# DVE's queue set by a table of slots, statistics of the input taken at the front, and value copies on ACT, in an attention and mixture-of-experts layer

## The diff under test

Five things are changed. (1) The value copies (`p_v0`, `p_v1`) go from DVE to ACT. (2) DVE's order in a slot is: the maxima of the slot, then what `DVE_ORDER` lists, where "reads" are the uses of this slot, "sub" the subtraction, "heads" the normalising of heads (now in slot 1, before in slot 2 behind the subtraction), "search" the top-2 search of the router's logits (now in slot 3); in slot 7 `o2` is read before the subtraction and the router's logits after it. (3) The input's layer statistics are taken in four groups (batch 0, batch 1, batches 2 and 3, batches 4 to 7): three groups ahead of the loop, the last behind the second maxima of the first batch. They have tiles of their own for all batches. (4) POOL computes their coefficients for a whole group at a time, all ahead of its loop. (5) The input of all batches is loaded at the front. The computation is the same.

```diff
+LN1_GROUPS = [range(0, 1), range(1, 2), range(2, 4), range(4, 8)]
...
+DVE_ORDER = [("sub",), ("reads", "heads"), ("sub",), ("reads", "search"), ("sub", "reads"), ("reads",), ("sub", "reads"), ("o2", "sub", "f_router")]
+DVE_USES = ("rank", "visits", "g2", "g3", "d0", "d1", "f_out0", "f_out1", "f_router", "bias", "o0", "o1", "o2", "o3")
...
-DVE_USES = ("rank", "visits", "g2", "g3", "d0", "d1", "f_out0", "f_out1", "f_router", "bias", "p_v0", "p_v1", "o0", "o1", "o2", "o3")
...
             load_x(2)
+            load_x(3)
             load_ctx(2)
+            for b in range(4, B):
+                load_x(b)
...
-            load_x(3)
             spread_max(0, 1)
             for b in range(1, B):
-                if b + 3 < B:
-                    load_x(b + 3)
                 if b + 2 < B:
...
+            def coefficients(n, at, mv, var, rstd, shift, stats_sem, link, ready):
+
+                width = at.stop - at.start
+                pool.wait_ge(stats_sem, n + 1)
+                nc.gpsimd.tensor_tensor(var[:, at], mv[:, at, 1], eps_tile[:, 0:width], ALU.add).then_inc(link, 1)
+                pool.wait_ge(link, n * 3 + 1)
+                nc.gpsimd.tensor_tensor(rstd[:, at], var[:, at], minus_half[:, 0:width], ALU.pow).then_inc(link, 1)
+                pool.wait_ge(link, n * 3 + 2)
+                nc.gpsimd.tensor_tensor(var[:, at], mv[:, at, 0], rstd[:, at], ALU.mult).then_inc(link, 1)
+                pool.wait_ge(link, n * 3 + 3)
+                nc.gpsimd.tensor_tensor(shift[:, at], zeros[:, 0:width], var[:, at], ALU.subtract).then_inc(ready, 1)
+
+            def layernorm_1(n):
+
+                at = slice(LN1_GROUPS[n].start * ST, LN1_GROUPS[n].stop * ST)
+                coefficients(n, at, ln1_mv, ln1_var, ln1_rstd, ln1_shift, ln1_stats, ln1_link, ln1_coeff)
...
             layernorm_1(1)
+            for n in range(2, len(LN1_GROUPS)):
+                layernorm_1(n)
...
-                    if i == 4 and b + 3 < B:
-                        layernorm_1(b + 3)
...
+            def stats_1(n):
+
+                for b in LN1_GROUPS[n]:
+                    dve.wait_ge(x_in[b], 16)
+                    for t in range(b * ST, b * ST + ST):
+                        nc.vector.bn_stats(ln1_tiles[:, t, :], x1[:, t, :]).then_inc(ln1_bn, 1)
+                dve.wait_ge(ln1_bn, LN1_GROUPS[n].stop * ST)
                 nc.vector.memset(dve_carrier[:, :], 0.0)
-                for t in tiles:
-                    last = nc.vector.bn_aggr(ln_mv[:, ln, t % ST, :], ln_stats[:, ln, t % ST, :])
-                last.then_inc(done, 1)
-
-            def stats_1(b):
-
-                dve.wait_ge(x_in[b], 16)
-                if b > 0:
-                    dve.wait_ge(ln1_coeff, b)
-                stats(0, b, range(b * ST, b * ST + ST), ln1_bn, ln1_stats)
+                for b in LN1_GROUPS[n]:
+                    for t in range(b * ST, b * ST + ST):
+                        last = nc.vector.bn_aggr(ln1_mv[:, t, :], ln1_tiles[:, t, :])
+                last.then_inc(ln1_stats, 1)
...
-            stats_1(0)
-            stats_1(1)
+            for n in range(len(LN1_GROUPS) - 1):
+                stats_1(n)
             dve.wait_ge(set_up, 8)
             route = dve_route(dve)
             strict_order, largest, choose, place = route[0:4]
             for b in range(-1, B - 1):
                 for i in range(PAIR_SLOTS):
-                    if i == 0:
-                        misc_reads(b - 1, PAIR_SLOTS - 1)
-                    else:
-                        misc_reads(b, i - 1)
                     take_max(b + 1, FIRST_ORDER[i] if b < 0 else i)
                     if i % 4 == 3:
                         turn_max(b + 1, i // 4)
-                    if b >= 0 and i not in LESS_MAX_POOL:
-                        less_max(b, i)
-                    if i == 2 and b > 0:
-                        normalise_heads(b - 1)
-                    if i == 4 and b + 3 < B:
-                        stats_1(b + 3)
+                    for what in DVE_ORDER[i]:
+                        if what == "sub" and b >= 0 and i not in LESS_MAX_POOL:
+                            less_max(b, i)
+                        elif what == "reads":
+                            misc_reads(b, i)
+                        elif what == "heads" and b > 0:
+                            normalise_heads(b - 1)
+                        elif what == "search" and b >= 3:
+                            largest((b - 3) * ST, (b - 2) * ST)
+                        elif (what, b) in misc_at(b, i) or (what, b - 2) in misc_at(b, i):
+                            misc_read_of(what, b if what == "o2" else b - 2)
+                    if (b, i) == (-1, 1):
+                        stats_1(len(LN1_GROUPS) - 1)
                     if (b, i) == (2, 4):
                         strict_order()
-                    if b >= 3 and i == 2:
-                        largest((b - 3) * ST, (b - 2) * ST)
-            misc_reads(B - 2, PAIR_SLOTS - 1)
             largest((B - 4) * ST, SEGMENTS[1][0])
...
-                act.wait_ge(ln1_coeff, b + 1)
+                act.wait_ge(ln1_coeff, next(n for n, group in enumerate(LN1_GROUPS) if b in group) + 1)
                 if b >= 2:
                     made(act, "p_x", b - 2)
                 for t in range(ST):
-                    last = nc.scalar.activation(xn[:, b % 2, t, :], x1[:, b * ST + t, :], ACT.Identity, scale=ln_rstd[:, 0, t:t + 1],
-                                                bias=ln_shift[:, 0, t:t + 1])
+                    at = b * ST + t
+                    last = nc.scalar.activation(xn[:, b % 2, t, :], x1[:, at, :], ACT.Identity, scale=ln1_rstd[:, at:at + 1],
+                                                bias=ln1_shift[:, at:at + 1])
                 last.then_inc(xn_ready, 1)
...
+                elif name in ("p_v0", "p_v1"):
+                    nc.scalar.activation(v_one[:, b % 2, int(name[-1]), :, 0:HD], src[:, 0:D].rearrange("p (h n) -> p h n", h=H),
+                                         ACT.Copy).then_inc(misc_read[m], 1)
```

More of the change, by code:

```diff
@@ L182, in program @@
         row_number = sb("row_number", [P, 1])
-        minus_half = sb("minus_half", [P, ST])
-        eps_tile = sb("eps_tile", [P, ST])
-        zeros = sb("zeros", [P, 4 * ST])
+        minus_half = sb("minus_half", [P, NT])
+        eps_tile = sb("eps_tile", [P, NT])
+        zeros = sb("zeros", [P, NT])
         dve_carrier = sb("dve_carrier", [P, 1])
@@ L208, in program @@
         ctx_t = sb("ctx_t", [P, 3, KT, S])
[L209 to L213, removed]
+        ln1_tiles = sb("ln1_tiles", [P, NT, 6])
+        ln1_mv = sb("ln1_mv", [P, NT, 2])
+        ln1_var = sb("ln1_var", [P, NT])
+        ln1_rstd = sb("ln1_rstd", [P, NT])
+        ln1_shift = sb("ln1_shift", [P, NT])
+        ln_stats = sb("ln_stats", [P, ST, 6])
+        ln_mv = sb("ln_mv", [P, ST, 2])
+        ln_var = sb("ln_var", [P, ST])
+        ln_rstd = sb("ln_rstd", [P, ST])
+        ln_shift = sb("ln_shift", [P, ST])
         xn = sb("xn", [P, 2, ST, D])
@@ L831, in _ @@
             nc.gpsimd.memset(v_one[:, :, :, :, HD:HD + 1].rearrange("p a t h n -> p (a t h) n"), 1.0).then_inc(set_up, 1)
[L833 to L844, removed]
-                if b > 0:
-                    pool.wait_ge(xn_ready, b)
-                layernorm(0, b, ln1_stats, ln1_link, ln1_coeff)
+            def coefficients(n, at, mv, var, rstd, shift, stats_sem, link, ready):
[11 more added lines that the diff above has]
+                coefficients(n, at, ln1_mv, ln1_var, ln1_rstd, ln1_shift, ln1_stats, ln1_link, ln1_coeff)
             def layernorm_2(b):
@@ L853, in layernorm_2 @@
                     pool.wait_ge(h_ready, b)
-                layernorm(1, b, ln2_stats, ln2_link, ln2_coeff)
+                coefficients(b, slice(0, ST), ln_mv, ln_var, ln_rstd, ln_shift, ln2_stats, ln2_link, ln2_coeff)
             def mask_k(b):
@@ L917, in _ @@
         def _(dve):
-            def stats(ln, at, tiles, bn_done, done):
-                for t in tiles:
-                    nc.vector.bn_stats(ln_stats[:, ln, t % ST, :], x1[:, t, :]).then_inc(bn_done, 1)
-                dve.wait_ge(bn_done, at * ST + ST)
-                nc.vector.memset(dve_carrier[:, :], 0.0)
-                for t in tiles:
-                    last = nc.vector.bn_aggr(ln_mv[:, ln, t % ST, :], ln_stats[:, ln, t % ST, :])
-                last.then_inc(done, 1)
-            def stats_1(b):
-                dve.wait_ge(x_in[b], 16)
-                if b > 0:
-                    dve.wait_ge(ln1_coeff, b)
-                stats(0, b, range(b * ST, b * ST + ST), ln1_bn, ln1_stats)
+            def stats_1(n):
[4 more added lines that the diff above has]
+                dve.wait_ge(ln1_bn, LN1_GROUPS[n].stop * ST)
+                nc.vector.memset(dve_carrier[:, :], 0.0)
+                for b in LN1_GROUPS[n]:
+                    for t in range(b * ST, b * ST + ST):
```

(18 more changed lines are left out.)

## The computation

```python
def _layernorm(x, axis=-1, eps=1e-05):
    m = jnp.mean(x, axis=axis, keepdims=True)
    v = jnp.var(x, axis=axis, keepdims=True)
    return (x - m) / jnp.sqrt(v + eps)

def _L0_xattn_ref(query, key, value, Wq, bq, Wk, bk, Wv, bv, Wo, bo):
    Q = _split_heads(query @ Wq.T + bq)
    K = _split_heads(key @ Wk.T + bk)
    V = _split_heads(value @ Wv.T + bv)
    Qf = jnp.fft.fft(Q, axis=-1)
    Kf = jnp.fft.fft(K, axis=-1)
    scores = jnp.abs(jnp.einsum('bhsd,bhtd->bhst', Qf, Kf)) / np.sqrt(HEAD_DIM).astype(np.float32)
    w = jax.nn.softmax(scores, axis=-1)
    out = jnp.einsum('bhst,bhtd->bhsd', w, V)
    out = out.transpose(0, 2, 1, 3).reshape(query.shape[0], query.shape[1], EMBED)
    return out @ Wo.T + bo

def _moe_forward(x, ...):
    logits = flat @ router_w.T
    topk_scores, topk_idx = jax.lax.top_k(logits + router_bias, TOPK)
    topk_scores = jax.nn.softmax(topk_scores, axis=-1)
...
    hidden = jax.nn.silu(gate_all) * up_all
    down_all = jnp.einsum('nke,ked->nkd', hidden, down_proj)
    out = jnp.einsum('nk,nkd->nd', combine, down_all)
    sh_hidden = jax.nn.silu(flat @ sh_gate.T) * (flat @ sh_up.T)
    return out + sh_hidden @ sh_down.T

x = x + xattn(_layernorm(x), ctx, ctx)
x = x + ffn(_layernorm(x))
```

## Baseline

| | before |
|---|---|
| time, median of 3 runs | 383.45 us (381.49 to 384.42) |
| profiled execution: time, span | 380.44 us, 378.6 us |
| granted TensorE clock, mean | 0.957 of full |
| busy over the span: PE, DVE, ACT, POOL | 322.3 (85%), 255.2 (67%), 211.7 (56%), 197.5 (52%) us |
| chain that ended last: PE, DVE, issue | 53%, 25%, 11% |
| busy in 62.0 to 85.4 us: PE, DVE, ACT, POOL | 20.85, 21.93, 19.00, 13.97 us of 23.40 |

### Profiler output for the unedited kernel

How to read it: one execution, slowest core, us unless ns; L and a number is a source line. 1 busy time by engine, 2 the same in 40 slices (tenths; PEclk the granted TensorE clock), 3 DMA queues, 4 the chain that set the end, 5 groups by cost and what they waited for, 6 DMA issues and landing times.

```text
span 378.6 us, 7019 instructions
## 1 busy us (share of the span) xinstructions
PE 322.3 (85%) x2241; PEld 215.3 (57%) x2241; DVE 255.2 (67%) x573; ACT 211.7 (56%) x362; POOL 197.5 (52%) x217
## 2 busy tenths in 40 slices
PE   3698979888997997979879689899899999999850
PEld 2365545555654654545546344665478888888430
DVE  1069798989979979987899776454234444444287
ACT  2425879598787795884766867210045555454300
POOL 3323766547565665482444588727426655666400
PEclk9999999999999999998899779879999999999995
DMA  7203644434640633516512222218445544542196
GB/s 213 88 1 141 198 177 169 156 84 155 223 166 15 214 140 119 153 67 203 199 46 113 111 91 74 90 45 307 141 143 156 163 146 145 151 148 78 37 371 258
DMA packets 37314, 53.87 MB, mean 142 GB/s; under 512 B 7450, under 2 KB 30109, under 8 KB 35232
## 3 DMA queue, kind: packets, MB, share of 16 engines
q1 hardware_dynamic: 33488, 44.77, 35.7%
q0 software_dynamic: 3792, 8.66, 6.7%
HBM read 40.16 MB, written 15.21 MB: 146 GB/s over the span
## 4 chain that ended last, share of the span: by engine, by line
PE 53%; DVE 25%; issue 11%; POOL 4%; ACT 4%; DMA 2%; SPq 1%; DVEq 0%; POOLq 0%; ACTq 0%
PE ps L1218 15%; PE ps L694 11%; DVE neg_max L951 8%; PE ps L715 6%; PE ps L1336 5%; PE ps L1251 4%; PE ps L1363 3%; POOL sorted_rows L532 3%; PE ps L683 3%; DVE o_norm L969 2%; PE ps L1212 2%; DVE w_gu L630 2%; DVE x L599 2%; PE ps L706 1%; DVE z L940 1%
## 5 line engine op out<-in xcount | busy, mean ns | idle before, releaser
L951 DVE TENSOR_REDUCE neg_max<-ps 128x4 f32<-128x1024 f32 x64 | 77.5, 1213 | 26.7 <-PE ps L1363 13.8
L1113 ACT ACTIVATE z<-ps 128x1024 f32<-128x1024 f32 x60 | 61.3, 1022 | 36.9 <-PE ps L1336 35.6
L878 POOL TENSOR_TENSOR z<-z,all_max 128x1024 f32<-128x1024 f32 x22 | 53.9, 2449 | 43.2 <-ACT z L1113 43.1
L1336 PE MATMUL ps<-q_t,k_head 32*128 32x256 f32 x448 | 65.1, 409 | 6.7 <-ACT z L1113 4.3
L572 POOL DMA_INDIRECT y_dram<-xn,ids x47 | 46.2, 984 | 39.8 <-issue 28.9
L1122 ACT ACTIVATE z<-z 128x1024 f32<-128x1024 f32 x60 | 63.1, 1051 | 5.6 <-POOL z L878 3.1
L1363 PE MATMUL ps<-k_head,q_t 32*128 32x512 f32 x224 | 64.9, 656 | 0.0
L1336 PEld LDWEIGHTS ps<-q_t,k_head 32*128 32x128 f32 x448 | 39.3, 188 | 28.3 <-issue 15.1
L940 DVE TENSOR_TENSOR z<-z,all_max 128x1024 f32<-128x1024 f32 x38 | 49.4, 1299 | 0.3 <-ACT z L1113 0.3
L694 PE MATMUL ps<-w_gu,xn_t 128*128 x188 | 48.4, 380 | 0.0
L582 DVE TENSOR_TENSOR k_t<-ps,k_t 128x128 f32<-128x128 f32 x47 | 13.7, 292 | 45.5 <-ACT k_t L649 45.5
(11 more groups left out here) (141 smaller groups left out, 541.0 us busy)
## 6 DMA issues: line engine op xcount, KB each, us to landing
all_max<-max_dram SPq DMA_DIRECT2D x16, 1024.0 KB, 4.7
ctx_t<-sorted_rows SPq DMA_DIRECT2D x47, 136.0 KB, 2.3
w_gu<-y_dram SPq DMA_DIRECT2D x8, 512.0 KB, 7.3
sorted_rows<-clear_tile SPq DMA_DIRECT2D x17, 136.0 KB
x<-in_x SPq DMA_DIRECT2D x8, 256.0 KB, 5.2
ctx_t<-in_ctx_t SPq DMA_DIRECT2D x8, 256.0 KB, 5.4
w_gu<-in_gate SPq DMA_DIRECT2D x4, 512.0 KB, 6.3
w_gu<-in_up SPq DMA_DIRECT2D x4, 512.0 KB, 7.5
```

What stands on the lines that cost most here:

```text
L878: nc.gpsimd.tensor_tensor(z_tile(b, u, kt), z_tile(b, u, kt), all_max[:, u // 2, u % 2, :], ALU.add).then_inc(less_max_done[1], 1)
L951: nc.vector.tensor_reduce(neg_max[:, g, 8 * hp:8 * hp + 8].rearrange("p (j t) -> p j t", t=ST)[:, :, t], src.rearrange("p r (m k) -> p (r ...
L1113: nc.scalar.activation(z_tile(b, u, kt), ps_slot[SLOT_AT["t", b, i] % SCORE_SLOTS].rearrange("p r n -> p (r n)"), ACT.Abs).then_inc(abs_do ...
L1336: last = nc.tensor.matmul(dst[:, r, m * S:m * S + S], k_head[at, b % QK, m, g, kt * P:kt * P + P], q_t[at, b % QK, g, :], start=True, stop ...
```

## A guess before measuring

DVE's length and queue order were taken to set the pace, with PE close behind. From 383.5 us, 8 saved in the loop and 1 lost at the front gave about 376.5 us, range 370 to 383.5.

## Timing with the edit

Run time went down by 4.8%.

The changed kernel took 363.74 us (median of 4 runs, 363.59 to 366.13), the kernel before, in the same runs, 382.69 us (381.49 to 384.42). The ratio is 0.9516 with a 95% interval of 0.9459 to 0.9573. Of the size of the gain less is sure than of its sign: 26 later runs of the kernel before spread from 374.92 to 383.86 us, with medians of 379.27 and 379.28 us in two groups, so the four runs here lie at the upper end. Against 379.27 us the ratio would be 0.959; the gain is 15.5 to 19 us.

What follows compares the result with a forecast made beforehand.

Steps and rivals of the forecast that it cites:

- the front: Ahead of the loop: eight tiles of statistics, about 4 us, delay the first maxima about 2 us, half given back: 1 us lost.
- 8 forecast: In the loop: 1.2 us saved a batch over six and a half batches, 8 us in all.
- PE waits for DVE's reads: From 50 to 225 us PE waited 10.1 us before transposes and 2.9 before projections for DVE to copy attention output.
- the bank of the third output group: Before the transposes of L1212: this bank, which they wait for, is freed a subtraction (1.2 us) earlier.
- the move of the heads: On DVE in the loop: the heads' 2.2 us would stand in a slot where no maximum is subtracted; no saving given.
- PE's floor: In the loop: PE's own 20.6 to 20.9 us a batch limit how much of the savings is paid out.
- a window of 23.4 us for a batch: Steady stretch: a batch takes about 23.4 us, with DVE 21.93 us and PE 20.85 us busy.
- forecast fall of 1.2 us a batch: In the loop: a batch can fall to about 22.2 us at best guess.
- a lower clock might take part of the gain: From 179 us the granted clock is already 0.93, so part of the gain there may go; no size given.
- The 10 us of DVE work: Value copies and input statistics leave DVE's loop: 1.9 us for batches still doing statistics there, 0.8 for the rest.
- The rival that did not come: ACT's normalisation slot, 3.6 us of work in 2.9, hands scores over late: 387 us; slower by over 1% had chance 0.07.

## Review

### Why the prediction fell short

The prediction said faster, by 7 us, to 376.5 us; the kernel became faster, to 363.7 us, which is 19 us below the median of the kernel before beside it (382.69 us) and 15.5 us below that of its later runs (379.27 us). The forecast lies 12.8 us above the measured time, and the profiled executions tell where: 3.2 us in the loop (11.2 us saved, 8 forecast), 3.8 at the front (2.8 saved, 1 lost forecast), 2.8 behind the loop, where nothing was forecast, and 3.0 because the sum started from 383.45 us while the profiled execution of the kernel before took 380.44. The cause below is that of the loop's part. Most of the front's part and all of the last stretch's go with a higher granted clock that the change did not aim at, and so are luck as far as is known.

**The main cause.** In the kernel before, DVE held up TensorE in two ways at once. DVE's queue was nearly full (23.49 of the 25.83 us of a batch), and its order put the normalising of the heads, the top-2 search and a maximum ahead of a short read that freed a PSUM bank: the data of that read were ready at 140.5 us and it began at 144.4, and PE stood 2.2 us in each batch with a search. The change takes both away, and a batch falls to 23.95 us, of which PE is busy 23.08. Neither part pays much alone. With the old order put back into the changed kernel (copies on ACT, statistics at the front) the time was 376.55 us, a ratio to before of 0.9959, and such a batch took 27.44 us; with the new order alone, copies and statistics back in DVE's loop, it was 376.04 us, a ratio of 0.9917, and the batch 25.07 us; with both 0.9516 (0.959 against the later runs of the kernel before). That the place of the read counts, and not DVE's busy time alone, is shown by one step: in the kernel with the old order, moving only the search, 0.6 us, from ahead of the read to behind it took the time from 376.55 to 368.53 us and the batch from 27.44 to 25.10 us, while DVE's busy time hardly changed (22.48 and 22.38 us). That DVE's length counts where it is nearly full is shown by the statistics: put back into the loop they cost 0.67 us a batch when the copies were on DVE too (busy 24.50 of 25.07 us) and 0.12 us when they were not (22.32 of 24.07). Part of DVE's busy time in these kernels is no work but a wait for POOL: the heads' multiplication took 1.15 us in such a batch of the kernel before, 0.69 in the changed one and 2.45 with the copies back on DVE. How much of the gain is owed to that was not separated.

**Right: that PE waits for DVE's reads.** That PE's idle time came from DVE's late reads of attention output (10.1 + 2.9 us), and that DVE and PE were both near their limits, is what the runs show. The 10.1 us became 0.9.

**Wrong: which read PE waited for.** The prediction had the transposes wait for the bank of the third output group, which is now read 1.2 us earlier. That is so of three stands of 0.7 us. The other 8.1 of the 10.1 us, stands of 1.55 to 2.18 us, were ahead of other transposes, for the first group's bank, whose read stood behind heads, search and maximum. The prediction put no price on the move of the heads, and did not name that of the search; these take the long stands away. The search alone, moved behind that read in the kernel with the old order, was worth 2.3 us a batch.

**Wrong: the length of a batch, and so PE's floor.** The prediction took a window of 23.4 us for a batch. It was a round stretch and not a period: from one turn of the maxima to the same turn of the next batch it is 25.83 us. PE's "floor of 20.6 to 20.9 us" was PE's share of nine tenths of a batch; PE is busy 22.85 us of a whole batch before and 23.08 after. The forecast fall of 1.2 us a batch, to 22.2 us, became 0.9 to 1.9 us in four of the steady batches, to 23.95 us, and 3.4 us in the one that had run at the lower clock: 11.2 us over the loop in place of 8. The room above PE's busy time was put about right (23.4 less 20.85 is 2.55 us, and 25.83 less 22.85 is 2.98); that 1.2 us of it would be paid out was too little, as 1.88 us were.

**Wrong: the clock was counted as a cost only.** The prediction said that a lower clock might take part of the gain. The rows show the reverse: a stand of PE can end in the lower clock, so taking stands away can give more than their length. With the old order put back, PE stood 2.34 us ahead of four transposes; they took 1.11 us in place of 0.66, the four projections behind them 1.91 in place of 1.03, and the clock granted over those 4 us was 0.57 of full, which mixes the two levels of 1.2 and 2.4 GHz. With a stand of 1.62 us the same transposes took 0.66 us and the clock stayed at 1.00. The Trainium skill says in "TensorE: Matmul & The Clock Gate", section "What's actually happening", that the throttled state is the default and that activity releases it. The rows above agree: slow matmuls stand behind an idle PE, and once it had worked on, the scores of the same batch were at full speed again. In the kernel before, one batch took 27.39 us at 0.94 where its neighbour took 25.83 at 1.00: 1.6 us that no longer occur. The stretch from the first transposes behind the loop to the end, unchanged by the diff, went from 144.55 us at 0.95 to 141.33 us at 0.97. All that follows the last turn of the maxima, that stretch and the 27 us ahead of it, runs the same instructions in all eight kernels of this study and took 167.7 to 171.6 us: 171.1 to 171.6 in the three that copy the values on DVE, where the granted clock was 0.86 to 0.93 over 24 us of it, and 167.7 to 168.8 in the five that copy on ACT, where it was 1.00. So the 2.8 us there go with the clock too: PE's busy time fell by 2.9 us. Why it falls in some and not in others was not tried.

**Wrong: savings were added up where two limits each had to be lifted.** The 10 us of DVE work and the earlier reads stood in one sum, less a share for PE's floor. As each part alone gave less than 1% against its own runs of before, no such sum could have told which share is paid; the question for each part is whether the other limit still holds.

**Wrong: the front.** It was put at 1 us lost. The last group of statistics did take 3.4 us (19.47 to 22.85 us) and PE did wait 1.6 us for the maxima behind it, but the first turn of slot 7 came 2.8 us earlier than before. Most of that is again the clock: the first transposes took 0.63 us against 1.09, and the scores behind them 1.14 us against 2.09. PE also began 0.4 us earlier (5.29 against 5.68 us). In two other kernels with the same front the first matmuls were as slow as in the kernel before (transposes of 1.09 us), and their turn came at 32.9 and 33.0 us, against 33.48 before. So the front itself gained about 0.5 us, though a group of four batches stands in it. That the statistics and copies which no longer stand in its later slots pay for the group fits this, but was not tried by itself: with the statistics back in the loop that turn came at 31.8 us, at yet another pattern of the clock.

**The rival that did not come.** The feared other way, to 387 us, was ACT handing over its scores late, with 3.6 us of work in a slot of 2.9. A copy took it 0.38 us, it was busy 20.45 of 23.95 us, and PE waited for it as much as before (4.2 against 4.1 us over the loop).

### What to carry to other kernels

Measure a loop from one instruction to its next occurrence before any floor or saving is worked out; a round window need not be a period. In a queue in order, put reads that free a shared buffer ahead of long work that nobody waits for, and count what stands ahead of each such read, since 0.6 us in the wrong place cost 2.3 us a batch here. When two engines are both nearly full, try the parts of a change together before one is given up: here two parts of less than 1% each made 4.1 to 4.8%.

### What was not expected of the hardware

Inside the loop, with the old order put back, a stand of PE of 2.33 to 2.34 us was followed by slow matmuls in each of three batches (the transposes took 0.98, 1.11 and 1.11 us); one of 1.62 us was not, there or in four batches of the kernel with the search moved (0.65 to 0.66 us). In the kernel before, three stands of 2.18, 2.18 and 2.16 us were all followed by transposes at full speed (0.66 us); only behind the last of them were the next matmuls slow, four projections in 1.31 us where they took 1.03 a batch earlier:

```profile
170.63 0.66 PE L1212 MATMUL ps<-ident,h_all 128*128 128x128 f32 x4 [2.16 <-DVE o_blocks L1018]
171.13 1.31 PE L1218 MATMUL ps<-wv,ctx_t 128*128 128x256 f32 x4
```

So stands of about one length went either way here. That is how 0.6 us of work on DVE came out as 2.3 us in a batch.

Two operations of DVE, both with two inputs in SBUF, waited out an operation of POOL that was already running: the heads' multiplication took 0.69 us when it came first and 2.77 us when POOL's subtraction had started 0.14 us before it, and DVE's subtraction 3.40 us in place of 1.23. POOL waited in turn, with 2.72 us in place of 2.35. The Trainium skill says in "SBUF — State Buffer", section "SBUF: two separate sides", that the port pair the two engines share is an exclusive lock, held by whoever starts first for the whole instruction. The trace agrees: a start 0.14 us behind POOL's cost the multiplication 2.1 us. The changed kernel happens to be on the good side of it in its steady batches (0.69 us in three of them, though 2.16 and 2.63 us in the two before). With the third output group read behind the subtraction (370.19 us) or the copies back on DVE (370.97 us) that multiplication took 2.77 and 2.45 us in the same batches, and in both kernels the last batch of the loop took 26.92 us in place of 23.58.
